# Output stores moved to ScalarE's DMA queue, and the order of the attention stage rewritten, in a convolution and attention kernel

### What does this kernel compute?

```python
# x: (16, 512, 32, 32); M = 32 models, C = 16 channels, Hd = 64 hidden
perception = concatenate([x] + eight_shifted_copies(x), axis=1)
per_g = perception.reshape(b, M, 9 * C, h, w)
hdn = relu(einsum('bmchw,mdc->bmdhw', per_g, w1) + b1)
x = x + einsum('bmdhw,mcd->bmchw', hdn, w2) + b2

xf = x.reshape(B, 512, 1024)
theta = einsum('oc,bcn->bno', theta_w, xf) + theta_b      # 128 x 512 weights
phi   = einsum('oc,bcn->bon', phi_w, xf) + phi_b
g     = einsum('oc,bcn->bno', g_w, xf) + g_b
attn  = softmax(einsum('bno,bom->bnm', theta, phi), axis=-1)
y = einsum('bnm,bmo->bno', attn, g)
z = einsum('co,bno->bcn', w_w, y) + w_b
return batch_norm(z) + x
```

### Which lines change?

The four output stores of an image are begun on ScalarE in place of SyncE, at places in ScalarE's list. The lists of TensorE, ScalarE, VectorE and SyncE in `batch` are reordered; GpSimd's stays. On SyncE rows are sent ahead of the fetch of the row before in more places, and the second-next image's window loads are no longer between two stores. On TensorE the attention products of quarters 2 and 3 stand at other places among the slots of the next image, and output steps are split in two with other work between them for quarter 0. No instruction of arithmetic and no transfer is added or removed. The diff:

```diff
--- before.py
+++ after.py
@@ -275,11 +275,6 @@
                     for w in added:
                         load_window(n, w)
 
-            def store_quarter(n, j):
-                sp.wait_ge(out_added, n * 8 + 2 * j + 2)
-                sp.dma_start(out[n, :, j * QUARTER:(j + 1) * QUARTER].rearrange("(k p) n -> p k n", p=P),
-                             x1[:, :, j * QUARTER:(j + 1) * QUARTER]).then_inc(stored[j // 2], 16)
-
             def row_back(i):
                 return rows_out[i].rearrange("(a r) (b n) -> (r b) a n", a=4, b=4)
 
@@ -302,30 +297,28 @@
 
             def batch(n, has_next, has_second):
                 if has_next:
-                    load_freed(n + 1, GROUPS - 1)
+                    load_freed(n + 1, 3)
+                send_g(n)
                 send_row(n, 0)
-                send_g(n)
+                fetch_g(n)
+                send_row(n, 1)
                 fetch_row(n, 0)
-                send_row(n, 1)
-                fetch_g(n)
+                send_row(n, 2)
                 fetch_row(n, 1)
-                for i in range(2, 5):
-                    send_row(n, i)
-                    fetch_row(n, i)
+                fetch_row(n, 2)
+                send_row(n, 3)
+                fetch_row(n, 3)
+                send_row(n, 4)
                 send_row(n, 5)
-                store_quarter(n, 0)
+                fetch_row(n, 4)
                 fetch_row(n, 5)
                 send_row(n, 6)
-                store_quarter(n, 1)
+                send_row(n, 7)
                 fetch_row(n, 6)
-                send_row(n, 7)
                 fetch_row(n, 7)
-                store_quarter(n, 2)
                 if has_second:
                     load_freed(n + 2, 0)
                     load_freed(n + 2, 1)
-                store_quarter(n, 3)
-                if has_second:
                     load_freed(n + 2, 2)
 
             def load_w_main(grp):
@@ -497,9 +490,8 @@
                 hidden_shared(n, s)
 
             def batch(n, has_next):
-                every = range(GROUP_PAIRS)
                 project(n, 0, TH)
-                dx(n, SLOTS - 1)
+                dx(n, 7)
                 project(n, 0, PH)
                 project(n, 1, PH)
                 project(n, 0, G)
@@ -509,46 +501,59 @@
                 scores(n, 2)
                 project(n, 1, TH)
                 scores(n, 3)
+                if has_next:
+                    mains(n + 1, 0, range(0, 3))
                 scores(n, 4)
                 if has_next:
-                    mains(n + 1, 0, every)
+                    mains(n + 1, 0, range(3, 4))
                     hidden_shared(n + 1, 0)
                 scores(n, 5)
                 if has_next:
                     mains(n + 1, 1, range(0, 1))
                 scores(n, 6)
                 attend(n, 0, has_next)
-                if has_next:
+                scores(n, 7)
+                output(n, 0, 0)
+                if has_next:
+                    mains(n + 1, 1, range(1, 3))
                     dx(n + 1, 0)
-                    mains(n + 1, 1, range(1, 3))
-                outputs(n, 0)
-                scores(n, 7)
+                output(n, 0, 1)
                 attend(n, 1, has_next)
                 if has_next:
                     mains(n + 1, 1, range(3, 4))
                     hidden_shared(n + 1, 1)
-                outputs(n, 1)
-                if has_next:
-                    mains(n + 1, 2, every)
+                output(n, 1, 0)
+                output(n, 1, 1)
+                if has_next:
+                    mains(n + 1, 2, range(0, 4))
+                    mains(n + 1, 3, range(0, 1))
                     hidden_shared(n + 1, 2)
                 attend(n, 2, has_next)
                 if has_next:
                     dx(n + 1, 1)
-                    mains(n + 1, 3, every)
-                outputs(n, 2)
-                if has_next:
+                output(n, 2, 0)
+                output(n, 2, 1)
+                if has_next:
+                    mains(n + 1, 3, range(1, 4))
+                    hidden_shared(n + 1, 3)
                     dx(n + 1, 2)
-                    hidden_shared(n + 1, 3)
-                    image_slot(n + 1, 4)
-                    mains(n + 1, 5, every)
+                    mains(n + 1, 4, range(0, 4))
+                attend(n, 3, has_next)
+                if has_next:
+                    dx(n + 1, 3)
+                    hidden_shared(n + 1, 4)
+                output(n, 3, 0)
+                output(n, 3, 1)
+                if has_next:
+                    mains(n + 1, 5, range(0, 4))
                     hidden_shared(n + 1, 5)
-                attend(n, 3, has_next)
-                if has_next:
                     dx(n + 1, 4)
-                outputs(n, 3)
-                if has_next:
-                    image_slot(n + 1, 6)
-                    image_slot(n + 1, 7)
+                    mains(n + 1, 6, range(0, 4))
+                    hidden_shared(n + 1, 6)
+                    dx(n + 1, 5)
+                    mains(n + 1, 7, range(0, 4))
+                    dx(n + 1, 6)
+                    hidden_shared(n + 1, 7)
 
             pe.wait_ge(w_main_loaded[0], 16)
             for q in range(GROUP_PAIRS):
@@ -616,6 +621,11 @@
                 act.wait_ge(g_landed, (n + 1) * 16)
                 nc.scalar.copy(g_hi[:, :, :].rearrange("p k (a c) -> p a k c", a=4), squares(g_raw)).then_inc(g_rounded, 1)
 
+            def store_quarter(n, j):
+                act.wait_ge(out_added, n * 8 + 2 * j + 2)
+                act.dma_start(out[n, :, j * QUARTER:(j + 1) * QUARTER].rearrange("(k p) n -> p k n", p=P),
+                             x1[:, :, j * QUARTER:(j + 1) * QUARTER]).then_inc(stored[j // 2], 16)
+
             def round_y(n, j):
                 act.wait_ge(y_summed, n * QUARTERS + j + 1)
                 if j > 0:
@@ -627,9 +637,8 @@
                     relu(n, s, q)
 
             def batch(n, has_next):
-                every = range(GROUP_PAIRS)
                 bias_projection(n, 0, TH)
-                round_x1(n, SLOTS - 1)
+                round_x1(n, 7)
                 bias_projection(n, 0, PH)
                 bias_projection(n, 1, PH)
                 bias_projection(n, 0, G)
@@ -639,45 +648,57 @@
                 bias_projection(n, 1, TH)
                 exp_rows(n, 2)
                 exp_rows(n, 3)
+                round_g(n)
                 round_row(n, 0)
-                round_g(n)
                 exp_rows(n, 4)
                 if has_next:
-                    relus(n + 1, 0, range(0, 2))
+                    relus(n + 1, 0, range(0, 1))
                 round_row(n, 1)
                 if has_next:
-                    relus(n + 1, 0, range(2, 4))
+                    relus(n + 1, 0, range(1, 4))
+                round_row(n, 2)
                 exp_rows(n, 5)
-                round_row(n, 2)
+                round_y(n, 0)
                 exp_rows(n, 6)
-                round_y(n, 0)
                 round_row(n, 3)
                 exp_rows(n, 7)
+                store_quarter(n, 0)
                 round_y(n, 1)
+                if has_next:
+                    relus(n + 1, 1, range(0, 3))
                 round_row(n, 4)
-                if has_next:
-                    relus(n + 1, 1, every)
+                store_quarter(n, 1)
+                if has_next:
+                    relus(n + 1, 1, range(3, 4))
                 round_row(n, 5)
                 round_y(n, 2)
                 if has_next:
                     round_x1(n + 1, 0)
                     relus(n + 1, 2, range(0, 3))
+                    round_x1(n + 1, 1)
                 round_row(n, 6)
                 if has_next:
                     relus(n + 1, 2, range(3, 4))
-                    round_x1(n + 1, 1)
-                    relus(n + 1, 3, range(0, 2))
                 round_row(n, 7)
                 if has_next:
-                    relus(n + 1, 3, range(2, 4))
+                    relus(n + 1, 3, range(0, 3))
+                store_quarter(n, 2)
+                if has_next:
                     round_x1(n + 1, 2)
-                    relus(n + 1, 4, every)
+                    relus(n + 1, 3, range(3, 4))
+                round_y(n, 3)
+                if has_next:
                     round_x1(n + 1, 3)
-                round_y(n, 3)
-                if has_next:
-                    for s in range(5, SLOTS):
-                        relus(n + 1, s, every)
-                        round_x1(n + 1, s - 1)
+                    relus(n + 1, 4, range(0, 4))
+                store_quarter(n, 3)
+                if has_next:
+                    relus(n + 1, 5, range(0, 3))
+                    round_x1(n + 1, 4)
+                    relus(n + 1, 5, range(3, 4))
+                    relus(n + 1, 6, range(0, 4))
+                    round_x1(n + 1, 5)
+                    relus(n + 1, 7, range(0, 4))
+                    round_x1(n + 1, 6)
 
```

(92 more changed lines are left out.)

### Where does the old version spend its time?

The page is one execution under the profiler, slowest core; times in us unless marked ns, Lnnn a source line. Parts: engine busy times, 40 slices in busy tenths (PEclk is TensorE's granted clock), DMA queues, the critical chain, the costliest instruction groups (busy, mean ns, idle before and its releaser), DMA issues.

```text
span 1737.5 us, 23755 instructions
## 1 busy us (share of the span) xinstructions
PE 1551.6 (89%) x8324; PEld 838.4 (48%) x8324; DVE 875.1 (50%) x1200; ACT 765.2 (44%) x1205; POOL 249.6 (14%) x134
## 2 busy tenths in 40 slices
PE   5899898989989899898998989899898998989986
PEld 1265453645445364453645436354553654536455
DVE  0265363645627365373744627455273653737464
ACT  1444354444535454354443535454344543534442
POOL 0030020301103020020301203021030300203021
PEclk8899999999999999999999999999999999999998
DMA  9675766757576485765757566575765757656325
GB/s 284 156 240 186 242 216 190 245 185 245 180 232 232 152 272 175 242 229 151 260 192 246 187 218 227 175 259 179 250 230 148 257 187 238 216 183 233 124 92 175
DMA packets 179006, 361.84 MB, mean 208 GB/s; under 512 B 12336, under 2 KB 120880, under 8 KB 178992
## 3 DMA queue, kind: packets, MB, share of 16 engines
q1 hardware_dynamic: 178992, 361.66, 64.2%
HBM read 252.56 MB, written 109.05 MB: 208 GB/s over the span
## 4 chain that ended last, share of the span: by engine, by line
issue 85%; POOL 12%; DMA 1%; DVE 1%; PE 1%; POOLq 0%; ACT 0%; DVEq 0%; SPq 0%
POOL probs L885 12%; DMA rows_out<-probs 1%; DMA x_lo<-rows_out 1%; DVE x_lo L752 0%; PE ps L463 0%; PE ps L465 0%; PE ps L464 0%; DVE probs L743 0%; ACT x_hi L613 0%; POOLq L883 0%; DVE x L770 0%; POOLq L896 0%; DVE arena L758 0%; DVE neg_max L725 0%; ACT y_hi L623 0%
## 5 line engine op out<-in xcount | busy, mean ns | idle before, releaser
L397 PE MATMUL ps<-windows,w_main 128*64 128x512 f32 x2048 | 501.2, 616 | 51.9 <-ACT hidden L585 19.0
L885 POOL TENSOR_TENSOR probs<-probs,row_inv 128x1024 f32<-128x1024 f32 x128 | 248.9, 1950 | 1459.2 <-DVE row_inv L731 1459.2
L585 ACT ACTIVATE hidden<-ps,columns 128x512 f32<-128x512 f32 x512 | 315.4, 689 | 248.5 <-PE ps L408 228.6
L397 PEld LDWEIGHTS ps<-windows,w_main 128*64 128x64 f32 x2048 | 130.3, 138 | 375.8 <-issue 191.8
L417 PE MATMUL ps<-hidden,w2s 128*32 128x512 f32 x1024 | 148.9, 656 | 77.5 <-DVE x L706 77.5
L752 DVE TENSOR_TENSOR x_lo<-x_lo,x_hi 128x1024 fp32r<-128x1024 f32 x128 | 170.4, 1331 | 70.4 <-ACT x_hi L613 69.5
L713 DVE TENSOR_TENSOR x_lo<-x,x_hi 128x512 fp32r<-128x512 f32 x128 | 88.5, 691 | 221.8 <-ACT x_hi L593 219.9
L706 DVE SCALAR_TENSOR_TENSOR x<-ps,columns,windows 128x512 f32<-128x512 f32 x128 | 95.3, 744 | 200.4 <-DMA out<-x 104.6
L608 ACT ACTIVATE probs<-ps,neg_max 128x1024 f32<-128x1024 f32 x128 | 142.8, 1116 | 102.7 <-DVE neg_max L725 98.3
L613 ACT CAST x_hi<-x_lo 128x1024 fp32r<-128x1024 f32 x128 | 134.1, 1047 | 113.5 <-DMA x_lo<-rows_out 113.5
L725 DVE TENSOR_REDUCE neg_max<-ps 128x1 f32<-128x1024 f32 x128 | 155.2, 1213 | 53.6 <-PE ps L450 51.4
(11 more groups left out here) (55 smaller groups left out, 1541.8 us busy)
## 6 DMA issues: line engine op xcount, KB each, us to landing
windows<-in_x SPq DMA_DIRECT2D x208, 562.0 KB, 7.6
rows_out<-probs SPq DMA_DIRECT2D x128, 512.0 KB, 5.1
x_lo<-rows_out SPq DMA_DIRECT2D x128, 512.0 KB, 4.4
out<-x SPq DMA_DIRECT2D x64, 512.0 KB, 3.6
windows<-in_x SPq DMA_DIRECT2D x32, 421.5 KB, 7.1
windows<-in_x SPq DMA_DIRECT2D x32, 409.9 KB, 8.2
windows<-in_x SPq DMA_DIRECT2D x32, 281.0 KB, 9.3
rows_out<-hidden SPq DMA_DIRECT2D x16, 512.0 KB, 2.8
```

Of the source, the lines that this page charges most:

```text
L397: mm(ps[rows, hidden_bank(s, q), :], w_main[:, p, which, :], shifted(windows[:, w, :], unit // UNITS, half), start=True, stop=False, skip_ ...
L585: activation(hidden[:, q, :], ps[:, hidden_bank(s, q), :], ACT.Relu, bias=b1s[:, column:column + 1]).then_inc(hidden_ready, 1)
L885: nc.gpsimd.tensor_tensor(rows, rows, row_inv[:, e].to_broadcast([P, PIXELS]), ALU.mult).then_inc(normalized, 1)
```

### How fast was the old version?

| | before |
|---|---|
| median of 3 runs | 1736.95 us |
| profiled execution, its own time | 1739.32 us |
| its span | 1737.5 us |
| TensorE busy (mean granted clock 0.962) | 1551.6 us, 89% |
| VectorE busy | 875.1 us, 50% |
| ScalarE busy | 765.2 us, 44% |
| GpSimd busy | 249.6 us, 14% |
| DMA | 361.84 MB, mean 208 GB/s |
| median from issue to landing of a store of 512 KB | 3.6 us |
| one slot at full clock: eight mains, the shared step, the dx step | 3.66, 1.14, 1.06 us |

### Did it help?

Change in run time: -5.8%.

The kernel after takes 1636.51 us (median of 4 runs, 1630.47 to 1645.28) against 1737.13 us before: a ratio of 0.9425, 95% interval 0.938 to 0.9471. The prediction was 1638 us, 1612 to 1695 us. The execution profiled after is the longest of its four, 1645.28 us.

The account below looks back on a forecast made before the run. TensorE, busy 89% of the span, was taken to bound the kernel. Removing wait and clock loss, 15 x (5.3 + 2.7) = 120 us, gives 1617 us; about 21 us given back makes 1638 us, range 1612 to 1695 us.

Parts of the forecast that it names:

- The wait goes: TensorE's dx matmuls, waiting once per image for x1 and the last output store, would stop waiting: 15 x 5.3 us.
- cover: Behind the last output matmuls, TensorE has 10.7 us of work; the sum is done 9.9 us after them, even with late landing.
- the sooner landing: At the last output store: part of the window loads now waits for the moved slot; no size given.
- The clock behind the wait: After the dx wait the granted clock averages 0.67 over 8.12 us; this loss of 2.7 us per image should go.
- ScalarE's queue: Stores on ScalarE: the last might start 1 us later, behind the relus; no gain of its own counted.
- The time given back: About 21 us returned for short new waits at rows and at ScalarE, which now holds the stores in order.
- The way to a slower kernel: Last attention product, some 7 us earlier, waits for its row: 2 us per image added, about 1767 us; slower: chance 0.06.

### Why was the prediction right, and where terms of it were off?

The main cause of the gain: once per image TensorE's dx step had waited for the last output store to land, since VectorE's sum in front of it overwrites what that store reads. That was 77.5 us of standing, and TensorE's clock fell after 14 of the 15 stands. The new order puts the last attention product and its output ahead of slot 5, and so the store ahead of the window loads that slot 5 frees. With these two moves alone the kernel took 1667.1 us, 70 of the 100 us.

- **The wait goes.** The prediction took away 15 x 5.3 us. In the kernel after the dx step has no wait for x1. Right.
- **Why it goes.** The prediction named mainly cover: work behind the last output matmuls (two slots' mains, two shared steps and a dx, 10.7 us) would hide a store that lands as late as before. In the kernel with those two moves and four copies of 562 KB put in front of the store (cover there one shared step less, 3.66 x 2 + 1.14 + 1.06 = 9.5 us), VectorE's sum waited 102.0 us for it, before 104.6 us, and the dx matmuls waited 0.4 us in the whole run. So cover alone is enough for the wait. But the sooner landing, which the prediction mentioned only in passing, gives most of it too: with only the loads of slot 5 moved behind the store, and TensorE's list untouched, the kernel took 1676.5 us and the wait fell to 26.9 us. The two overlap and cannot be added.
- **The clock behind the wait.** The prediction priced it at 2.7 us per image, 40 us in all, and let it go with the wait. At that place it went: in one image of the kernel after the dx step takes 1.06 us, in one before 1.93 us. With the loads alone moved, 1.2 to 2.1 us of standing were left per image, and 12 of these 15 stands cost no clock: it was 1.00 over the next 4 us. But the kernel after stands at a new place, and there the clock falls in 12 of 15 images. So over the whole run the lower clock cost TensorE's busy time 52.5 us before and 41.6 us after, worked out from the two traces: some 11 us came back and not 40.
- **ScalarE's queue.** The prediction gave it no gain of its own. With the stores alone moved there the kernel took 1733.7 us, a ratio of 0.9988 (0.997 to 1.0007); with the stores put back on SyncE in the new order, 1635.2 us. It neither gave nor cost anything that can be measured.
- **The time given back: the term that was mis-sized.** The prediction gave back about 21 us for "short new waits at rows and at ScalarE". The new wait is not short: the first main of slot 1 waits for the first relu, 59.0 us where it was 19.0 us, up to 6.1 us at once, and this is where the clock falls. It comes from DMA: the loads that slot 5 frees now start later, the DMA engines are full (share 1.01 to 1.05 in one image) until g and the next image's first rows are sent, and g's send lands after 5.2 us in place of 2.8 us (medians). The relu stands behind g in ScalarE's list. Over the runs the wait follows that landing: 2.6 us and 18.0 us of wait with those loads halved; 3.8 us and 39.8 us with only the loads moved; 5.0 us and 45.9 us with the tail moved as well; 8.2 us and 88.4 us with the four copies on top. With the loads halved the time was 1594.1 us: a cost of up to 42 us, twice the term.
- **What made up for it.** The prediction counted nothing for TensorE's other waits, and they fell too: without those for x1 and for the first relu it stood for 89.4 us before and for 53.5 us after. The trace names part of it: mains waiting for the exps, 16.4 us before and no line after; scores for VectorE's split, 10.0 us and 1.4 us; attention products for the split of their rows, 24.2 us and 16.4 us. The first of these had fallen to 3.9 us, and the last to 14.3 us, with the tail and the loads moved alone; the second comes with the remaining orders, which took the time from 1667.1 us to 1636.5 us. Which of the many moves does that was not tried apart. So the sum landed at 1638 us because a loss that was too small, a clock gain that was too large and gains that were left out cancelled; that it came within 2 us was luck.
- **The way to a slower kernel.** It held that the last attention product, some 7 us earlier, would stand for its row. In the 15 images of the kernel after that have a next one, only the first attention product ever waits for its rows, three times, for 1.0 us each; the other four such waits are in the last image. The rows' trips were not the limit there.

### What carries over to other kernels?

A transfer that something overwrites or waits for should be begun ahead of a burst of loads that nobody needs soon, whichever queue it is on: here one line moved on the engine that begins the DMA was worth about 57 us. Work that is put between a store and the step that needs it hides the store even when it lands late. When a move makes loads start later, look at what is sent first after them: the backlog can turn up as a wait on another engine, here 59.0 us in all, half an image on.

### What did the runs show of the hardware that was not expected?

- A second queue did not overtake: the last store took 7.0 us to the sum it releases on ScalarE's queue and 6.9 us on SyncE's, with the same loads begun ahead of it.
- The price of a stand is not in proportion to it, and its length alone does not decide. Behind a stand of 1.80 us the granted clock was 1.00; behind 4.80 us it was 0.50, 1.2 GHz, for 4.54 us; behind 5.27 us it averaged 0.67 over 8.12 us. But in the kernel after, over the 4 us that followed, it was 1.00 behind a stand of 3.44 us and 0.57 behind one of 2.46 us. Taking 77.5 - 26.9 = 50.6 us off 15 stands, by the one move of the loads, brought the clock behind them to 1.00 in 12 images.
